# Where a two-pass graph kernel loads the operands of its second pass: in the last block of the first pass, into the room of used-up features

## What was changed

What lay in the second pass on GpSimd's queue goes to ScalarE's, and most of it to an earlier time. Each column block of first features is read for the last time in the last block of the first pass. There, its place in `h_high` and its place in `h_low` become two rooms of 256 KB. With the four blocks left out that the last second features are written to (0 to 3), and block 19, which isn't whole, 30 rooms result: 3 for the stored second features, 14 for the residuals of blocks 0 to 13, and 13 for the partial sums of blocks 1 to 13. The rooms of units 2i and 2i+1 are filled before unit 2i+6 of the last block is rounded up; the waits in `fill_room` are on products three units back. The third stored piece is loaded in block 0 of the second pass, as before. The three pieces are now split at units 7, 17 and 27 of that block, not at 21, 25 and 29. Later residuals and partial sums (of blocks 14 to 19) are loaded, still by GpSimd's queue, into the same rooms when their first user is through. The buffers `x_in`, `x1`, `part`, `turned` and `fold` have no part in this any more.

```diff
-BACK = (21, 25, 29)
+AHEAD_OF_LOADS = 6
+BACK = (7, 17, 27)
+ROOMS = [2 * g + k for g in column_blocks(LAST) if LAST - HELD < g < LAST for k in range(2)]
+S_ROOMS, X1_ROOMS, PART_ROOMS = ROOMS[:3], ROOMS[3::2], ROOMS[4::2]
...
+        def room_of(r):
+            at = (r % 2 * CHUNKS_OF_ALL + r // 2 * CHUNKS) * F
+            return room[:, at:at + CHUNKS * F]
...
-            for e in range(HELD, LAST):
-                pool.wait_ge(S["s_stored"], landed(LAST - HELD))
-                if e > HELD:
-                    pool.wait_ge(S["back_low"], e - HELD)
-                pool.dma_start(fold[:, :], s_dram[e - HELD]).then_inc(S["s_back"], 16)
...
             for t in range(BLOCKS):
-                if t + 2 < BLOCKS:
+                after = t + len(PART_ROOMS)
+                if t and after < BLOCKS:
+                    pool.wait_ge(S["part_stored"], landed(after))
                     pool.wait_ge(S["zt_made"], done(t))
-                    pool.dma_start(part_of[t % 2][:, 0:width(t + 2)], part_dram[t + 2][:, 0:width(t + 2)]).then_inc(
-                        part_in[t % 2], 16)
+                    pool.dma_start(part_of(after), part_dram[after][:, 0:width(after)]).then_inc(
+                        late_part_in[after], 16)
                 pool.wait_ge(S["out_made"], done(t))
...
-                if t + 2 < BLOCKS:
-                    pool.dma_start(x1_of[t % 2][:, :], x1_dram[t + 2]).then_inc(x1_in[t % 2], 16)
+                after = t + len(X1_ROOMS)
+                if after < BLOCKS:
+                    pool.wait_ge(S["x1_stored"], landed(after + 1))
+                    pool.dma_start(x1_of(after), x1_dram[after]).then_inc(late_x1_in[after], 16)
...
+            def load_s(i):
+                act.wait_ge(S["s_stored"], landed(i + 1))
+                act.dma_start(room_of(S_ROOMS[i]), s_dram[i]).then_inc(s_in[i], 16)
+
+            def fill_room(k):
+                if k % 2 or not AHEAD_OF_LOADS <= k < AHEAD_OF_LOADS + UNITS:
+                    return
+                i = (k - AHEAD_OF_LOADS) // 2
+                for r in (2 * FIRST_PASS[LAST][2 * i].g, 2 * FIRST_PASS[LAST][2 * i].g + 1):
+                    if r in ROOMS:
+                        act.wait_ge(lows_used, FIRST_PASS[LAST][2 * i + 1].n + 1)
+                    if r in S_ROOMS[:2]:
+                        load_s(S_ROOMS.index(r))
+                    if r in X1_ROOMS:
+                        at = X1_ROOMS.index(r)
+                        act.wait_ge(S["x1_stored"], landed(at + 1))
+                        act.dma_start(x1_of(at), x1_dram[at]).then_inc(x1_in[at], 16)
+                    if r in PART_ROOMS:
+                        at = PART_ROOMS.index(r)
+                        act.wait_ge(S["part_stored"], landed(at + 1))
+                        act.dma_start(part_of(at + 1), part_dram[at + 1]).then_inc(part_in[at], 16)
```

More of the change, by code:

```diff
@@ L190, in gnn_two_layers @@
         s_dram = nc.dram_tensor("s_dram", (BLOCKS - HELD, P, CHUNKS * F), F32, kind="Internal").ap()
-        h_high = sb("h_high", [P, CHUNKS_OF_ALL * F], F32R)
-        h_low = sb("h_low", [P, CHUNKS_OF_ALL * F], F32R)
         s_high = sb("s_high", [P, HELD * CHUNKS * F], F32R)
@@ L202, in gnn_two_layers @@
         minus_half = sb("minus_half", [P, CHUNKS])
+        with ExitStack() as first_pass:
+            h_high, h_low = (first_pass.enter_context(nc.sbuf_tensor(n, [P, CHUNKS_OF_ALL * F], F32R))
+                             for n in ("h_high", "h_low"))
+        room = sb("room", [P, 2 * CHUNKS_OF_ALL * F])
         wu = sb("wu", [F, F])
@@ L220, in gnn_two_layers @@
         h_tmp = [x_in, normed, x1, part]
-        x1_of = [x1, x_in]
-        part_of = [part, turned]
         stats = {k: sb(f"stats_{k}", [P, CHUNKS, 6]) for k in "u2"}
@@ L262, in gnn_two_layers @@
         zeros_made = sem("zeros_made")
-        part_in = [sem(f"part_in{i}") for i in range(2)]
-        x1_in = [sem(f"x1_in{i}") for i in range(2)]
+        part_in = [sem(f"part_in{i}") for i in range(len(PART_ROOMS))]
+        x1_in = [sem(f"x1_in{i}") for i in range(len(X1_ROOMS))]
+        s_in = [sem(f"s_in{i}") for i in range(len(S_ROOMS))]
+        late_part_in = {t: sem(f"late_part_in{t}") for t in range(len(PART_ROOMS) + 1, BLOCKS)}
+        late_x1_in = {t: sem(f"late_x1_in{t}") for t in range(len(X1_ROOMS), BLOCKS)}
         STAGES = ("u_stats", "u_aggr", "u_minus", "u_var", "u_rstd", "u_shift", "u_norm", "u_turned", "u_relu", "u_added",
@@ L269, in gnn_two_layers @@
                   "part_made", "zt_made", "zt_turned", "out_made", "back_high", "back_low")
-        STAGES_DMA = ("xu_in", "xr_in", "x1_stored", "part_stored", "s_stored", "s_back", "out_stored")
+        STAGES_DMA = ("xu_in", "xr_in", "x1_stored", "part_stored", "s_stored", "out_stored")
         S = {n: sem(n) for n in STAGES + STAGES_DMA}
@@ L282, in whole_of, with x1_of, part_of @@
             return (s_high, s_low)[k % 2][:, i * CHUNKS * F:(i + 1) * CHUNKS * F].bitcast(F32)
+        def room_of(r):
+            at = (r % 2 * CHUNKS_OF_ALL + r // 2 * CHUNKS) * F
+            return room[:, at:at + CHUNKS * F]
+        def x1_of(t):
+            return room_of(X1_ROOMS[t % len(X1_ROOMS)])
+        def part_of(t):
+            return room_of(PART_ROOMS[(t - 1) % len(PART_ROOMS)])[:, 0:width(t)]
         def adj_of(t):
@@ L381, in _ @@
             shifts("2", "l2", LAST)
-            pool.wait_ge(S["fold_made"], done(LAST))
-            pool.wait_ge(S["deg_mm"], done(LAST))
-            for e in range(HELD, LAST):
-                pool.wait_ge(S["s_stored"], landed(LAST - HELD))
-                if e > HELD:
-                    pool.wait_ge(S["back_low"], e - HELD)
-                pool.dma_start(fold[:, :], s_dram[e - HELD]).then_inc(S["s_back"], 16)
[L391 to L397, removed]
             for t in range(BLOCKS):
-                if t + 2 < BLOCKS:
+                after = t + len(PART_ROOMS)
+                if t and after < BLOCKS:
+                    pool.wait_ge(S["part_stored"], landed(after))
                     pool.wait_ge(S["zt_made"], done(t))
-                    pool.dma_start(part_of[t % 2][:, 0:width(t + 2)], part_dram[t + 2][:, 0:width(t + 2)]).then_inc(
-                        part_in[t % 2], 16)
+                    pool.dma_start(part_of(after), part_dram[after][:, 0:width(after)]).then_inc(
+                        late_part_in[after], 16)
                 pool.wait_ge(S["out_made"], done(t))
@@ L499, in take_z @@
                     act.dma_start(part_dram[e][:, 0:width(e)], part[:, 0:width(e)]).then_inc(S["part_stored"], 16)
+            def load_s(i):
[18 more added lines that the diff above has]
+                        act.dma_start(part_of(at + 1), part_dram[at + 1]).then_inc(part_in[at], 16)
             for b in range(BLOCKS):
                 for k, t in enumerate(FIRST_PASS[b]):
+                    if b == LAST:
+                        fill_room(k)
                     if k == 3 and b:
@@ L542, in _ @@
                     if b == 0:
+                        fill_room(UNITS + k)
                         if k == 3:
@@ L547, in _ @@
                             act.dma_start(x_in[:, :], x[LAST]).then_inc(S["xr_in"], 16)
+                            load_s(2)
                         if k in BACK:
[L549 to L552, removed]
+                            i = BACK.index(k)
+                            act.wait_ge(s_in[i], landed(1))
+                            at = second_at(HELD + i)[2]
+                            act.activation(h_high[:, at:at + CHUNKS * F], room_of(S_ROOMS[i]), ACT.Copy).then_inc(
                                 S["back_high"], 1)
@@ L711, in take_sum @@
                     dve.wait_ge(S["zt_turned"], done(t - 1))
-                    dve.wait_ge(part_in[t % 2], landed((t + 1) // 2 if t % 2 else t // 2))
-                    dve.tensor_tensor(r_t[:, 0:width(t)], z_banks[t % 2][:, 0:width(t)], part_of[t % 2][:, 0:width(t)],
-                                      ALU.add).then_inc(S["zt_made"], 1)
+                    if t <= len(PART_ROOMS):
+                        dve.wait_ge(part_in[t - 1], landed(1))
+                    else:
+                        dve.wait_ge(late_part_in[t], landed(1))
+                    dve.tensor_tensor(r_t[:, 0:width(t)], z_banks[t % 2][:, 0:width(t)], part_of(t), ALU.add).then_inc(S["zt_made"], 1)
                 else:
@@ L719, in finish @@
                 dve.wait_ge(S["zt_turned"], done(t))
-                dve.wait_ge(x1_in[t % 2], landed(t // 2 + 1))
+                if t < len(X1_ROOMS):
+                    dve.wait_ge(x1_in[t], landed(1))
+                else:
+                    dve.wait_ge(late_x1_in[t], landed(1))
                 if t:
@@ L726, in finish @@
                                                     scalar=d_sb[0:rows, at:at + 1],
-                                                    in1=chunk(x1_of[t % 2], c)[0:rows, :], op0=ALU.mult, op1=ALU.add)
```

(5 more changed lines are left out.)

## The program it belongs to

```python
def reference(x, adj, item_feat, W_item, b_item, W_user, b_user, W, b):   # x 10000x128, adj 10000x10000, f32
    h = relu(layernorm(x))
    x = x + relu(adj @ (item_feat @ W_item.T + b_item) + (h @ W_user.T + b_user))
    h = relu(layernorm(x))
    support = h @ W.T + b
    A = adj + eye(N)
    d = A.sum(axis=1) ** -0.5              # inf -> 0
    x = x + (d[:, None] * A * d[None, :]) @ support
    return x
```

## The kernel as it stood

| what | value |
|---|---|
| median of 3 runs | 2321.49 us (2320.66 to 2322.40) |
| the profiled execution: its own time, its span | 2316.18 us, 2314.3 us |
| mean granted TensorE clock | 0.994 |
| busy share PE, PEld, DVE, ACT, POOL | 98%, 78%, 88%, 70%, 43% |
| the chain that ended last | PE 87%, DVE 4%, DMA 3%, issue 3% |
| read from and written to HBM | 641.74 MB, 16.01 MB |

### One profiled run, no edit

One profiled execution on the slowest core, in us unless ns is written; L12 is line 12 of the kernel. 1 busy time (PEld: TensorE's weight loads), 2 busy tenths in 40 slices (PEclk: granted clock), 3 DMA queues, 4 the chain that ended last, 5 costly groups with the idle time before them and its releaser, 6 DMA issues.

```text
span 2314.3 us, 32457 instructions
## 1 busy us (share of the span) xinstructions
PE 2279.1 (98%) x10162; PEld 1814.5 (78%) x10162; DVE 2040.9 (88%) x3062; ACT 1625.1 (70%) x1877; POOL 1002.8 (43%) x574
## 2 busy tenths in 40 slices
PE   8999999999999999999999999999999999999998
PEld 5567777777787888888888888888896888888887
DVE  7899999999999999889888787877887998989997
ACT  4466666776887777777677666666676777777775
POOL 2567676786565556555455454545420000000001
PEclk9999999999999999999999999999999999999999
DMA  8898887787787777667676565656589999999997
GB/s 284 300 325 299 291 304 282 283 300 262 272 281 269 241 256 268 217 242 247 210 242 225 204 231 193 229 202 217 180 300 345 399 401 382 397 391 387 397 395 293
DMA packets 193008, 662.00 MB, mean 286 GB/s; under 512 B 22514, under 2 KB 23074, under 8 KB 192836
## 3 DMA queue, kind: packets, MB, share of 16 engines
q1 hardware_dynamic: 174944, 620.45, 75.1%
q10 hardware_dynamic: 12964, 23.48, 2.9%
q0 software_dynamic: 4928, 16.01, 1.8%
HBM read 641.74 MB, written 16.01 MB: 284 GB/s over the span
## 4 chain that ended last, share of the span: by engine, by line
PE 87%; DVE 4%; DMA 3%; issue 3%; POOL 1%; ACT 1%; ACTq 0%; SPq 0%; DVEq 0%; POOLq 0%
PE z L800 54%; PE z L807 27%; PE z L791 3%; DMA adj<-in_adj_main 2%; DVE acc L678 1%; POOL adj_low L354 1%; DVE adj_low L660 1%; PE ps_r L822 1%; PE z L875 1%; PE ps_r L849 1%; PE ps_t L817 1%; PE ps_r L830 1%; DVE x L646 1%; ACT adj_high L458 0%; DMA s_high<-x 0%
## 5 line engine op out<-in xcount | busy, mean ns | idle before, releaser
L458 ACT ACTIVATE adj_high<-adj 128x1024 fp32r<-128x1024 f32 (+2 forms) x1156 | 1169.5, 1024 | 456.8 <-PE z L800 199.3
L354 POOL TENSOR_TENSOR adj_low<-adj,adj_high 128x1024 fp32r<-128x1024 f32 (+1 forms) x382 | 896.1, 2354 | 696.7 <-ACT adj_high L458 687.0
L678 DVE TENSOR_TENSOR acc<-acc,adj 128x512 f32<-128x512 f32 (+1 forms) x1494 | 907.2, 677 | 3.3 <-DMA adj<-in_adj_main 0.7
L800 PE MATMUL z<-adj_high,h_high 128*128 128x512 f32 (+2 forms) x1728 | 700.7, 406 | 2.2 <-ACT adj_high L458 2.2
L800 PE MATMUL z<-adj_high,h_low 128*128 128x512 f32 (+2 forms) x1728 | 663.4, 385 | 0.0
L660 DVE TENSOR_TENSOR adj_low<-adj,adj_high 128x1024 fp32r<-128x1024 f32 (+2 forms) x432 | 504.4, 1188 | 59.0 <-ACT adj_high L458 35.9
L660 DVE TENSOR_TENSOR adj_low<-adj,ps_high 128x1024 fp32r<-128x1024 f32 (+2 forms) x342 | 394.7, 1154 | 178.4 <-PE z L807 142.6
L807 PE MATMUL z<-adj_low,h_high 128*128 128x512 f32 (+2 forms) x1728 | 528.7, 385 | 6.5 <-DVE adj_low L660 4.4
L800 PE MATMUL z<-adj_high,s_high 128*128 128x512 f32 (+1 forms) x1280 | 496.0, 388 | 1.9 <-ACT adj_high L458 1.9
L800 PE MATMUL z<-adj_high,s_low 128*128 128x512 f32 (+1 forms) x1280 | 492.3, 386 | 0.0
L467 ACT ACTIVATE ps_high<-adj 128x1024 fp32r<-128x1024 f32 (+2 forms) x342 | 330.8, 967 | 153.4 <-DVE adj_low L660 96.7
(11 more groups left out here) (92 smaller groups left out, 927.0 us busy)
## 6 DMA issues: line engine op xcount, KB each, us to landing
adj<-in_adj_main SPq DMA_DIRECT2D x1146, 512.0 KB, 5.0
adj<-in_adj_rest SPq DMA_DIRECT2D x46, 272.0 KB, 3.0
x_in<-in_x ACTq DMA_DIRECT2D x40, 256.0 KB, 5.0
adj<-in_item_t SPq DMA_DIRECT2D x10, 512.0 KB, 5.6
x_dram<-x ACTq DMA_DIRECT2D x20, 256.0 KB, 3.5
out_dram<-normed POOLq DMA_DIRECT2D x19, 256.0 KB, 5.5
part_dram<-part ACTq DMA_DIRECT2D x18, 256.0 KB, 2.8
x<-x_dram POOLq DMA_DIRECT2D x10, 256.0 KB, 6.5
```

What stands on the lines that cost most here:

```text
L354: pool.tensor_tensor(low(t), raw(t), high(t).bitcast(F32), ALU.subtract).then_inc(pool_lows, 1)
L458: act.activation(high(t), raw(t), ACT.Copy).then_inc(highs_made, 1)
L678: dve.tensor_tensor(acc[:, at], acc[:, at], raw(t)[:, at], ALU.add).then_inc(row_sums, 1)
L800: last = pe.matmul(z[:, 0:w], chunk(features[k], first + i)[0:t.rows, :], high(t)[:, i * w:(i + 1) * w], start=starts and i == 0 and k == ...
```

## A guess before measuring

TensorE was taken to set the pace nearly everywhere, with the DMA engines close behind in the second pass. Gains of 7 and 6 us less a 2 us cost made 11 us, so 2310 us, range 2301 to 2319 us.

## Timing with the edit

New time over old: 1.0108, so slower.

| kernel | median | ratio to the kernel before |
|---|---|---|
| before | 2320.66 us (5 runs) | |
| after | 2343.72 us (2339.74 to 2350.97, 5 runs) | 1.0108, 95% interval 1.009 to 1.0126 |

The change makes the kernel slower by 23 us. One part of the diff, not shown ahead of the prediction, turns out to matter most: to give `room` the same place as the first features, the change also moves where these are allocated.

A forecast was written before the change was run, and what follows sets the result against it.

The forecast's parts named there:

- The way to slower that was named: Last block, first pass: load bursts drain the unit ring, ScalarE waits, second pass begins late; about 2328 us; slower 0.06.
- The gain of 7 us from fewer loads in the second pass: Second pass from 1800 us: 7.1 MB fewer loads lift matmuls from 443 to 452 per 100 us; 7 of 10 us taken.
- The gain of 6 us at the start of the second pass: 1740 to 1800 us: pieces loaded long before end ScalarE's 7.9 us wait and recover 6 of 6.6 us of missing matmuls.
- The cost of 2 us in the last block of the first pass: Last block, first pass: 7.6 MB more brings DMA near full, some 30 issues join busy ScalarE; costs 2 us.

## Looking back

### Why the prediction was wrong

**The main cause.** The change is slower, 2343.7 us against 2320.7 us, because it allocates the first features elsewhere, not because of any load. TensorE takes pieces of the features as weights and streams the split units of the matrix (their high and low parts) past them. Before, both began at the same place within 512 bytes of a partition, which is called in step here; in the changed kernel the first features lie 64 bytes off that place. The step, the time from the start of one matmul of 512 columns to the next, is then longer: with first features in the second pass 233.3 ns, not 227.3 ns, and over both passes and all features 231.1 ns, not 227.3 ns (means after 600 us). Comparing the two kernels matmul by matmul over the whole launch, steps under 300 ns have grown by 32.9 us in all. The kernel before with nothing but the new order of allocation took 2349.1 us, 31 us more than the kernel before timed beside it. The changed kernel with 448 unused bytes ahead of the features, which bring them back in step, took 2315.4 us, 2.5 us less than the kernel before timed beside it.

**The step that failed outright: what the change removes, adds or moves.** The prediction summed the loads taken away, the wait taken away and the issues added, and put at nothing, without a word, what the diff does to stretches whose instructions it leaves alone. The diff also moved two allocations, and that is the missing term: 18.2 us of the loss fall between 700 and 1640 us, before the first load that was moved. With the two allocations moved in the kernel before and no load touched, the same stretch lost the same 18.2 us. The way to slower that was named (a burst of loads that drains the ring in the last block, and a second pass that begins late) is there only in small, see below. The range, 2301 to 2319 us, doesn't hold the measured time, though it does hold that of the changed kernel with its features in step.

**The gain of 7 us from fewer loads in the second pass: it was 0.** The prediction compared 452 matmuls in 100 us in the first pass with 443 in the second, read the difference as DMA engines that hold TensorE back (DMA share 1.01, ScalarE waiting 19.1 us for units), and expected most of it back. But the count mixes shapes: of the matmuls that start in those 100 us, 28 in the first pass have 128 columns or 1, and 12 in the second; those of 128 columns start some 109 ns apart. Between matmuls of 512 columns the mean step was 227.2 ns in the first pass and 227.3 ns in the second; there was nothing to win. In the changed kernel with its features in step, ScalarE's waits for units from 1850 to 2290 us fell from 19.1 to 6.1 us, and the same matmuls from 1800 us on took 0.0 us less. ScalarE's waits ended before TensorE needed its result, as its 91.4 us of waits for TensorE in that run say too.

**The gain of 6 us at the start of the second pass: right.** The same matmuls took 6.8 us less in the changed kernel and 7.1 us less with its features in step (1740 to 1800 us on the clock of the kernel before). ScalarE's waits for the stored features, 7.9 us in all before, are gone from both traces, and with the features in step TensorE is busy for all 60 us and has 268 matmuls in them, not 237 in 56.8 us. That the loads are earlier and that the pieces are split earlier changed together; no run took them apart.

**The cost of 2 us in the last block of the first pass: the size about right.** From 1640 to 1740 us on the clock of the kernel before it was 3.7 us in the changed kernel, of which 2.4 us stay with the features in step. DMA share goes to 0.91, 1.02 and 1.00 in the 20 us each from 1660 us on, from 0.72, 0.63 and 0.98. But the 2.4 us aren't spread over the block; nearly all fall on two matmuls of the second pass. Its first one starts 1.4 us later against the one before it than it did, and waits for `r_t`, which ScalarE makes from the last sums of the first pass; another one 20 us on starts 0.9 us later and waits for a low unit. From the timelines of ScalarE and TensorE with the features in step (start, duration, and in brackets the wait and who ended it):

```profile
1709.22 0.33 ACTq L530 DMA_DIRECT2D room<-part_dram  x1
1709.64 0.41 ACTq L526 DMA_DIRECT2D room<-x_dram  x1
...
1710.36 0.33 ACTq L530 DMA_DIRECT2D room<-part_dram  x1
1710.78 0.39 ACTq L526 DMA_DIRECT2D room<-x_dram  x1
...
1713.31 0.48 ACT L498 ACTIVATE r_t<-z,bu 128x272 f32<-128x272 f32 x1
...
1713.84 0.50 PE L840 MATMUL z<-adj_high,s_high 128*128 128x512 f32 x1 [1.28 <-ACT r_t L498]
...
1734.48 0.73 PE L847 MATMUL z<-adj_low,s_high 128*128 128x512 f32 x2 [0.70 <-DVE adj_low L695]
```

The first wait, 1.27 to 1.29 us long, stands in the traces of all three kernels with the earlier loads, and in none of the three without. ScalarE issues the added loads itself (ACTq), four of them in the 4.1 us before that `r_t`, at 0.33 to 0.41 us each. So the part of the prediction's cost that is seen is ScalarE behind its own issues, and the second pass that begins late by it, at 1.4 us; that these issues and not the fuller DMA engines delay it is read from the order of the rows, and no run took the two apart.

The intended part of the change is so worth 7.1 - 2.4 = 4.7 us in these traces, and 2.8 us of it are lost again in the first 700 us of the profiled execution, where no load was changed. A jump of 2.3 us near 240 us is in it; jumps of 1.7 and 1.9 us stand at the same point in the two kernels whose features were moved and whose loads weren't, so the moved loads don't make it; what does is open. What 11 runs show is a gain of 0.15% (ratio 0.9985, 0.9975 to 0.9995). The forecast was a gain of 11 us; the loads alone gained 2.5 us, and 4.7 us by the two stretches where they act, since the 7 us in the second pass weren't there.

### What to carry to other kernels

When a diff moves or adds an allocation ahead of matmul operands, look at where the operands end up before weighing its loads. Here keeping weights and moving data at the same place within 512 bytes was worth over 1% of the time, and an unused pad of 448 bytes a partition bought it. When a change is judged, compare first a stretch that it shouldn't touch: 444 matmuls where 452 had been, in a stretch of unchanged code, said that the moved loads, which come later, weren't to blame there. And a difference in matmul counts between two stages is no sign of a lost pace until the steps of one shape are compared.

### What the runs showed of the hardware

- Placement alone changes the pace of matmuls of fp32r data with 512 columns and new weights for each. With weights and moving data in step within 512 bytes, the mean step was 227.0 to 227.4 ns in two kernels, whether the weights lay in the lower or the upper part of the memory. In the second pass, where a unit has one set of features, it was 229.3 ns with the weights 64 bytes below that place, 233.3 ns with them 64 bytes above it and 232.3 ns with them 128 bytes above, at a granted clock of 1.00 (that of the stretches from 1740 to 2290 us). Other distances weren't tried, so a period of 256 bytes isn't ruled out.
- Matmuls of 272 columns showed nothing of it: their mean step was 124.9 ns before, 125.2 ns with the first features 64 bytes off.
- It isn't the place itself that counts: with second features and units both 256 bytes past a multiple of 512, steps were 227.4 ns; with first features at 256 and units at 128, they were 232.3 ns.
- In the first pass, where matmuls with both sets of features take turns, those with second features slowed as well (231.0 ns with the first features 64 bytes off), though their own weights were in step.
- The records give neither side a wait. The Trainium skill, in "SBUF — State Buffer", section "Who interferes with whom", gives TensorE two independent read ports, for moving data and for weights, and says that it never waits on anyone. The traces differ from that: the steps depend on how weights and units lie to each other, 227.3 against 233.3 ns, so something does hold TensorE up. Whether it is its own two reads that hinder each other, or the writes of other engines to the high and low units, is open: all of these units begin at the same place within 512 bytes in every run. What inside the memory or the engine does it is open too.
- The Trainium skill, in "TensorE: Matmul & The Clock Gate", section "Back-to-back issue gap", gives about 216 ns for 512 columns as the gap of a matmul by itself, and less than that for a stream with weight loads. Neither figure is met here: the best mean step was 227.0 ns.
